# Edge sums fetched by node in the last update of a graph kernel, and adding scatters moved one stage on

### What is the reference?

```python
# network 0, end of each layer (h starts as x)
hag = segment_sum(msg, dst, n)
h = silu(typed_linear(hag, ntype, Wa))
h = h * alpha + x * (1.0 - alpha)
h = layernorm(h) * g + b
...
x = layernorm(x + (h @ ff_w + ff_b))
# network 1
edge_emb = edge_attr @ We + be
edge_agg = segment_sum(edge_emb, dst, n)
x_comb = concat([x, edge_agg], -1)
neigh = segment_sum(x_comb[src], dst, n)
x = layernorm(x + relu((x_comb + neigh) @ W1 + b1) @ W2 + b2)
```

### Which lines change?

In the last `update` only the 136 attention numbers are gathered by slot. The running sums are viewed as rows of 8 numbers, so that an index (times 33, plus 17 for the edge part) can point inside a row; VectorE makes both index tables at the start. After the 40 gathers, GpSimd gathers the 128 edge numbers by node with 25 more, straight into `edges` in SBUF, which `first_rows` reads. `h_slots` keeps node rows alone, and its stores wait only for the rows. The 14 scatters of this stage are issued in `first_rows`, after its 25 gathers of 128 numbers a row, and are awaited at its end. `edges` lies in memory that was the tile `a`, now part of `wide`, and two buffers of `messages` move into `wide` too.

```diff
-          "qkv1": range(204, 240), "tab1": range(240, 362), "att1": range(362, 378), "upd1": range(378, TILES)}
+          "qkv1": range(204, 240), "tab1": range(240, 362), "att1": range(362, 378), "upd1": range(0), "open": range(378, TILES)}
...
-        got = [s.sb(f"got{u}", [P, J, OWN]) for u in range(4)]
+        got = [s.sb(f"got{u}", [P, J, V]) for u in range(4)]
...
+        placed = s.sem("placed")
+        if edges is None:
+            sums, sum_at, edge_at = D.att_sums[l], K.end_slot, None
+        else:
+            sums = D.att_sums[l].rearrange("e (c d) -> (e c) d", d=HEADS)
+            sum_at, edge_at = s.sb("sum_at", [P, SLOTS], I32), s.sb("edge_at", [P, NT], I32)
...
-            for k in range(n):
-                if store:
-                    sp.wait_ge(fetched[k], 16 * J)
-                    sp.dma_start(out[k][:, :, P:2 * P], got[k % 4][:, :, V:OWN]).then_inc(edges_out[k % 4], 16)
             if store:
-                for u in range(4):
-                    sp.wait_ge(edges_out[u], 16 * len(range(u, n, 4)))
                 for k in range(n):
                     sp.wait_ge(graded, k + 1)
-                    sp.dma_start(out[k][:, :, 0:P], hx[:, part(k), 0:P]).then_inc(stored, 16)
+                    sp.dma_start(out[k], hx[:, part(k), 0:P]).then_inc(stored, 16)
...
+            if edges is not None:
+                pool.wait_ge(placed, 3)
             for k in range(n):
                 if k >= 4:
                     pool.wait_ge(scaled, k - 3)
-                    if store:
-                        pool.wait_ge(edges_out[k % 4], 16 * (k // 4))
                 for t in range(k * J, k * J + J):
-                    nc.gpsimd.indirect_dma_start(got[k % 4][:, t % J, :], None, D.att_sums[l],
-                                                 bass.IndirectOffsetOnAxis(ap=K.end_slot[:, t:t + 1], axis=0)).then_inc(fetched[k], 16)
+                    nc.gpsimd.indirect_dma_start(got[k % 4][:, t % J, :], None, sums,
+                                                 bass.IndirectOffsetOnAxis(ap=sum_at[:, t:t + 1], axis=0)).then_inc(fetched[k], 16)
+            if edges is not None:
+                for t in range(NT):
+                    nc.gpsimd.indirect_dma_start(edges[:, t, :], None, sums,
+                                                 bass.IndirectOffsetOnAxis(ap=edge_at[:, t:t + 1], axis=0)).then_inc(edges_in, 16)
             count_tiles(nc, K, D, pool, turns, turned_in)
             await_tiles(pool, turns, turned_in)
+            if edges is not None:
+                pool.wait_ge(edges_in, 16 * NT)
...
+            def place_rows():
+                if edges is not None:
+                    whole = (V + P) // HEADS
+                    nc.vector.tensor_scalar(sum_at[:, :], K.end_slot[:, :], whole, None, ALU.mult).then_inc(placed, 1)
+                    nc.vector.tensor_scalar(edge_at[:, :], K.end[:, :], whole, None, ALU.mult).then_inc(placed, 1)
+                    dve.wait_ge(placed, 2)
+                    nc.vector.tensor_scalar(edge_at[:, :], edge_at[:, :], V // HEADS, None, ALU.add).then_inc(placed, 1)
... first_rows:
-                    nc.gpsimd.indirect_dma_start(pair_rows[:, t, :], None, D.h_slots,
+                    nc.gpsimd.indirect_dma_start(h_rows[:, t, :], None, D.h_slots,
                                                  bass.IndirectOffsetOnAxis(ap=K.slot[:, t:t + 1], axis=0)).then_inc(rows_in[k], 16)
+            count_tiles(nc, K, D, pool, turns, counts_in)
+            await_tiles(pool, turns, counts_in)
...
-                dve.wait_ge(rows_in[k], 16 * m)
-                nc.vector.tensor_tensor(scaled[u][:, 0:m, :], pair_rows[:, tiles(k), P:2 * P],
+                nc.vector.tensor_tensor(scaled[u][:, 0:m, :], edges[:, tiles(k), :],
```

More of the change, by code:

```diff
@@ L669, in _, with update @@
                                            pri[:, :].unsqueeze(2).broadcast_to([P, RELS, QUAD]), ALU.mult, ALU.mult).then_inc(w_scaled, 1)
-def update(nc, K, D, l, hx, store, next_w, turns):
+def update(nc, K, D, l, hx, store, next_w, turns, edges):
     n = SLOTS // J
@@ L679, in update @@
     V = P + HEADS
-    OWN = V + (P if store else 0)
     with Stage(nc, f"upd{l}") as s:
@@ L701, in update @@
         turned_in = [s.sem(f"turned_in{k}") for k in range(BLOCKS)]
+        placed = s.sem("placed")
[4 more added lines that the diff above has]
+            sum_at, edge_at = s.sb("sum_at", [P, SLOTS], I32), s.sb("edge_at", [P, NT], I32)
         out = D.h_slots.rearrange("(k j p) d -> k p j d", p=P, j=J)
-        edges_out = [s.sem(f"edges_out{u}") for u in range(4)]
+        edges_in = s.sem("edges_in")
         block = s.block()
@@ L869, in grade @@
                                         ALU.add).then_inc(graded, 1)
+            place_rows()
             scale(0)
@@ L884, in _, with first_rows @@
                 grade(k)
-def first_rows(nc, K, D, tag, x, out):
+def first_rows(nc, K, D, tag, x, out, edges, turns):
     with Stage(nc, tag) as s:
@@ L899, in first_rows @@
             s.sem(x) for x in ("held", "e_turned", "e_copied", "x_turned", "x_copied", "joined", "kept"))
+        counts_in = [s.sem(f"counts_in{k}") for k in range(BLOCKS)]
         ff, we, we_turned, w_top, w_low, w_edge = (s.sb(x, [P, P]) for x in ("ff", "we", "we_turned", "w_top", "w_low", "w_edge"))
@@ L903, in first_rows @@
         marked, widened, biased = s.sem("marked"), s.sem("widened"), s.sem("biased")
-        pair_rows = s.sb("pair_rows", [P, NT, 2 * P])
+        h_rows = s.sb("h_rows", [P, NT, P])
         h_turn, e_turn, x_turn = ([s.sb(f"{x}{u}", [P, W]) for u in range(2)] for x in ("h_turn", "e_turn", "x_turn"))
@@ L948, in settle @@
                 for j in range(m):
-                    last = nc.tensor.transpose(h_flip[:, j * P:(j + 1) * P], pair_rows[:, k * J + j, 0:P], K.ident[:, :])
+                    last = nc.tensor.transpose(h_flip[:, j * P:(j + 1) * P], h_rows[:, k * J + j, :], K.ident[:, :])
                 last.then_inc(h_turned, 1)
@@ L2329, in _, with messages @@
                         nc.vector.tensor_scalar(normal[:, whole(c)], sums[:, whole(c)], off[:, 1:2], None, ALU.add).then_inc(moved, 1)
-def messages(nc, K, D, tag, down):
+def messages(nc, K, D, tag, down, room):
     RR, RS, RO = 8, 8, 6
@@ L2357, in messages @@
         run = [s.sb(f"run{u}", [P, W]) for u in range(2)]
-        out = [s.sb(f"out{k}", [P, J, P]) for k in range(RO)]
+        out = [room[:, k * W:(k + 1) * W].rearrange("p (j d) -> p j d", j=J) for k in range(2)] + [s.sb(f"out{k}", [P, J, P]) for k in range(2, RO)]
         pu = [s.ps(f"pu{k}") for k in range(2)]
@@ L2557, in build @@
     D.qkv = dram("qkv", (SLOTS * P, 3 * P))
-    D.h_slots = dram("h_slots", (SLOTS * P, 2 * P))
+    D.h_slots = dram("h_slots", (SLOTS * P, P))
     D.hidden = dram("hidden", (P, EP // 2))
@@ L2577, in build @@
         constants(nc, K)
+        wide = sb("wide", [P, (WINDOWS + 1) * P])
+        a = wide[:, 0:NP]
+        edge_rows = a.rearrange("p (t d) -> p t d", d=P)
         with ExitStack() as inner:
-            wide = sb("wide", [P, (WINDOWS + 1) * P], st=inner)
             hx = sb("hx", [P, SLOTS, ROW], st=inner)
@@ L2603, in build @@
                 w = sb("w1", [P, NTYPES, 3 * P], st=table) if l == 0 else None
-                update(nc, K, D, l, hx, l == LAYERS - 1, w, COUNTS[f"upd{l}"])
+                update(nc, K, D, l, hx, l == LAYERS - 1, w, COUNTS[f"upd{l}"], edge_rows if l == LAYERS - 1 else None)
             nc.clear_and_free_semaphores([K.weights, K.cleared, K.wiped, K.chunked])
             nc.all_engine_barrier(sem_only=True)
-        a, b, c = sb("a", [P, NP]), sb("b", [P, NP], F32R), sb("c", [P, NP])
+        b, c = sb("b", [P, NP], F32R), sb("c", [P, NP])
         x = sb("x", [P, NT, P])
@@ L2614, in build @@
                 rows = sb("y_rows", [P, NT, P], st=first_sums)
-                first_rows(nc, K, D, "open", x, rows)
+                first_rows(nc, K, D, "open", x, rows, edge_rows, COUNTS["open"])
                 adjacency(nc, K, D, "nb", rows, c, a, b, relu_bias=D.L1_gnn_b1, prepare=(up, *down),
@@ L2618, in build @@
             next_rows(nc, K, D, "mid", x, cols=c, weight=D.L1_gnn_W2, through=up, dram=D.rows)
-            messages(nc, K, D, "msg", down)
+            messages(nc, K, D, "msg", down, wide[:, NP:])
         K.isd, diagonal = sb("isd", [P, NP]), sb("diagonal", [P, P])
```

### Where does the old version spend its time?

How to read it: one execution, slowest core, us unless ns; L and a number is a source line. 1 busy time by engine, 2 the same in 40 slices (tenths; PEclk the granted TensorE clock), 3 DMA queues, 4 the chain that set the end, 5 groups by cost and what they waited for, 6 DMA issues and landing times. The chain is left out here.

```text
span 3165.0 us, 51293 instructions
## 1 busy us (share of the span) xinstructions
PE 2398.3 (76%) x14692; PEld 1849.4 (58%) x14692; DVE 1987.4 (63%) x4496; ACT 1495.4 (47%) x3063; POOL 1997.0 (63%) x1899
## 2 busy tenths in 40 slices
PE   1678894888886477886778888444869999996886
PEld 1455663666665344654678777434655666664775
DVE  6764444777776574443677777473437888886344
ACT  0133443777776343443455555342434555553444
POOL 5467886777777677886777777573017777774000
PEclk9975557999999575655899999756879999997898
DMA  9959996777766458999798888564826666662753
GB/s 296 243 213 400 388 394 209 205 206 200 206 199 164 93 107 334 397 371 315 229 282 274 280 278 276 159 139 148 241 81 180 192 193 194 194 193 82 264 189 115
DMA packets 510327, 721.75 MB, mean 228 GB/s; under 512 B 123693, under 2 KB 393716, under 8 KB 484192
## 3 DMA queue, kind: packets, MB, share of 16 engines
q1 hardware_dynamic: 223840, 427.67, 39.2%
q0 software_dynamic: 107568, 158.76, 20.5%
q10 hardware_dynamic: 178656, 132.04, 13.1%
HBM read 334.61 MB, written 383.69 MB: 227 GB/s over the span
## 5 line engine op out<-in xcount | busy, mean ns | idle before, releaser
L1728 POOL DMA_INDIRECT att_rows<-table,kvrow x784 | 745.6, 951 | 263.7 <-issue 233.6
L2395 POOL DMA_INDIRECT msg_rows<-rows,msg_src x392 | 384.1, 980 | 259.3 <-DMA msg_src<-in_src_pt 140.1
L1464 POOL DMA_INDIRECT matrix<-count,place x294 | 460.8, 1567 | 89.5 <-issue 89.5
L1751 PE MATMUL att_pq<-wide,att_near 128*128 x1568 | 338.6, 299 | 184.4 <-DVE att_prod L1976 97.7
L1530 DVE COPY tab_part<-tab_bank 128x512 f32<-128x512 f32 x400 | 257.5, 686 | 315.6 <-DMA table<-tab_part 270.0
L1751 PEld LDWEIGHTS att_pq<-wide,att_near 128*128 128x128 f32 x1568 | 249.9, 200 | 214.9 <-issue 212.7
L1577 PE MATMUL tab_bank<-wk,tab_kv 32*128 32x256 f32 x1600 | 335.2, 638 | 44.4 <-DVE tab_part L1530 42.8
L1549 ACT ACTIVATE tab_part<-tab_bank 128x512 f32<-128x512 f32 x400 | 217.1, 594 | 286.7 <-DMA table<-tab_part 251.2
L1753 PE MATMUL att_pq<-wide,att_far 128*128 x1568 | 318.2, 286 | 0.0
L1577 PE MATMUL tab_bank<-wv,tab_kv 32*128 32x256 f32 x1600 | 306.2, 573 | 0.0
L1976 DVE TENSOR_TENSOR att_prod<-att_rows,att_pq 128x512 f32<-128x512 f32 x196 | 134.3, 685 | 222.7 <-DMA att_rows<-table,kvrow 222.1
(11 more groups left out here) (465 smaller groups left out, 5510.6 us busy)
## 6 DMA issues: line engine op xcount, KB each, us to landing
table<-tab_part SPq DMA_DIRECT2D x200, 1024.0 KB
att_sums<-att_out ACTq DMA_DIRECT2D x98, 528.0 KB
gcn_cells<-matrix SPq DMA_DIRECT2D x50, 808.0 KB
att_sums<-att_out ACTq DMA_DIRECT2D x98, 272.0 KB
att_message<-in_ea_rows SPq DMA_DIRECT2D x98, 256.0 KB
msg_hidden<-hidden SPq DMA_DIRECT2D x196, 128.0 KB
sums<-msg_out ACTq DMA_DIRECT2D x98, 256.0 KB
nb_cells<-matrix SPq DMA_DIRECT2D x25, 808.0 KB
```

What stands on the lines that cost most here:

```text
L1464: nc.gpsimd.indirect_dma_start(D.matrix, place, K.count[:, col:col + 1], None, compute_op=ALU.add).then_inc(added[b % BLOCKS], 16)
L1728: nc.gpsimd.indirect_dma_start(rows[g % RR][:, j, :], None, D.table, bass.IndirectOffsetOnAxis(ap=K.kvrow[:, t:t + 1], axis=0)).then_inc(r ...
L1751: nc.tensor.matmul(pq[g % 2][:, j * P:(j + 1) * P], near[g % RE][:, j, :], queries[:, bass.ds(window[j], 1), :].rearrange("p t d -> p (t d ...
L2395: nc.gpsimd.indirect_dma_start(rows[g % RR][:, j, :], None, D.rows, bass.IndirectOffsetOnAxis(ap=src[:, t:t + 1], axis=0)).then_inc(rows_i ...
```

### What were the times without the change?

| | us |
|---|---|
| time, median of 3 runs | 3175.02 (3174.38 to 3177.94) |
| span of the profiled execution | 3165.0 |
| busy PE / DVE / ACT / GpSimd (POOL) | 2398.3 / 1987.4 / 1495.4 / 1997.0 |
| gathers of the last update begin | 2053.28 |
| gathers of the next stage begin | 2154.52 |
| the stage with the adjacency product begins | 2217.70 |

### Did it help?

New time over old: 1.0036, so close to no change.

The changed kernel takes 3185.48 us (3182.56 to 3190.76, 6 runs) against 3175.79 us before (3173.62 to 3177.94, 6 runs): ratio 1.0036, 95% interval 1.0025 to 1.0048. It is 9.7 us slower; 12 us faster was forecast.

A forecast was written before the change was run, and what follows sets the result against it. The prediction took the kernel, where the change acts, to be bounded by GpSimd's gather stream and then a landing, not arithmetic. Minus 13 us in the update plus 1 in the next stage gave 3163 us, range 3154 to 3177.

The forecast's parts named there:

- The update gets 13 us shorter: Last update: scatters and ten edge stores out, 25 gathers in, so the next stage starts at about 2141, 13 us sooner.
- scatters and stores drain together in a tail of 18 us: End of the last update: some 18 us are a tail in which both kinds of transfer drain together.
- The forecast's estimate for the new update: Last update: GpSimd issues until about 2137, then 3 us to land and 2 us of stage change.
- its sum of 2137, 3 and 2: Last update: end of GpSimd's issue, landing and stage change, given as a next-stage start at about 2141.
- Fourteen scatters take 26 us and land in about 3, so GpSimd ends level with the arithmetic: Stage after the update: fourteen scatters at 1.87 us fit GpSimd's idle 29.70 us, ending 1 to 2 us later at worst.
- The median of 3.4 us: Scatters of the last update before the change: median landing time, against 20.0 us for the slowest.
- Idle time of GpSimd (29.70 us): Stage after the update: GpSimd was idle for its last 29.70 us, so scatters there cost nearly nothing.
- The way to slower named ahead: Stage after the update: scatters need 20 us to land behind next-stage loads, giving back 18 us, 3180 us; slower 0.08.

### Why was the prediction wrong?

**The main cause.** One scatter, that of the last tile of 128 edges, which is padding alone, lands some 20 us after its issue in both kernels, and the change moved it from the end of the update to the end of the next stage. Before, it landed after 20.0 us while the other 13 took 5.6 at most; after, 22.0 against 3.8, with the DMA engines idle. The update lost the tail (101.2 to 87.2 us) and the next stage got it (63.2 to 81.6 us); with 4.3 us more in a later stage that makes 8.7 of the measured 9.7 us. All but one of this tile's 128 equal pairs are added into dummy cells. With these cells laid 196 bytes apart instead of 2, its scatter lands within 3.6 us and the next stage takes 63.2 us again; the time falls to 0.9973 of the kernel before on the same chip, where the change alone, in runs of its own, had 1.0036.

**"The update gets 13 us shorter": the size was right, the reason not.** It got 14.0 us shorter. The reason given was that scatters and stores drain together in a tail of 18 us. But in the kernel before with only the cells laid apart, scatters and stores still stood side by side, and the update took 85.4 us, with 1.9 us of wait for the stores instead of 18.0. The shared traffic was not slow; one scatter was, and the stores beside it. So the 14 us were not saved by the new way of fetching, which costs 2.0 us in the update when both kernels have the cells apart (87.4 against 85.4 us): the 25 new gathers keep GpSimd for 33.2 us where the 14 scatters took 27.4, and of these 5.8 us the 40 narrower gathers (50.1 against 51.8 us) and the seam (4.05 against 6.17 us of idle time) win 3.8 back. The forecast's estimate for the new update, GpSimd busy until some 84 us after its first gather and then 5 us of landing and stage change, was close: 83.0 and 4.17 us were measured (its sum of 2137, 3 and 2 is 2142, not 2141). The Trainium skill, "DMA: Bandwidth & Descriptors", section "Specifications", says that transfers under 512 bytes are done as read-modify-write. That would fit adds of 2 bytes, but all 14 scatters consist of these, and of them only the one with 127 adds into neighbouring cells was slow; no run here shows the read-modify-write itself.

**"Fourteen scatters take 26 us and land in about 3, so GpSimd ends level with the arithmetic": this step failed.** The issue is right (2182.93 to 2209.2 us, 26 us). The landing was not 3 us but 22.0, so the scatters ended with 21.54 us of idle GpSimd behind them and cost 18.4 us, not 1 to 2. The median of 3.4 us was taken for the new place and the maximum of 20.0 us for an effect of the old one; asking the old trace for the 14 scatters one by one would have shown that the maximum is the last one, with the 13 before it, under the same stores, at 5.6 us or less. Idle time of GpSimd (29.70 us) was a sound reserve for 26 us of issue, but not for 26 plus a landing of 22.

**The way to slower named ahead** (the scatters again need 20 us to land, 3180 us) is what happened in its number, but not its reason: the loads of the next stage were through by then. It put 18 us on this; 18.4 were measured. The forecast gave slower a chance of 0.08 and ended its range at 3177 us, below the time of this way.

**What no step foresaw: 4.3 us in the message stage.** This later stage gathers a row for every edge, by its source. It takes 534.6 to 540.7 us in the four traces with the change and 530.9 to 532.2 in the five without, its 392 gathers taking 995 to 1010 ns in the mean instead of 979 to 980. Even with the slow column cured, the change therefore costs 8.8 us (3154.46 against 3145.65 us). Neither 25 more gathers ahead of it (531.2 us), nor two store buffers moved (532.2), nor the changed SBUF layout of that stage as a whole (530.9), nor the place of the DRAM tensor that it reads (534.6 with the old place restored in the changed kernel) accounts for it. Why GpSimd issues these gathers more slowly there stays open; the changed instruction streams were not tried by themselves.

### What carries over to other kernels?

When a tail ends a stage, ask which single transfer it is and whether it is slow by its place or by itself: of the transfers of one line, look at the last and at the others apart, not at median and maximum. A slow transfer that is moved takes its time along; the stage that receives it needs idle time for its issue and its landing. Issuing it early did not hide it whole: with it first instead of last the stage still took 70.3 us, 7 more than with the cells apart. Where many small adds go to dummy cells, spread those cells: here a change of one line, without the change studied, made the kernel before faster (0.9942 of its time).

### What did the hardware show?

- 128 adding writes of 2 bytes, 127 of them into cells 2 bytes apart, took 20.0 to 22.0 us to land; with 196 bytes between the cells 3.6 us at most. (22.0 - 3.6) / 127 is 0.14 us for each. Only these two distances were tried, so what it is about the near cells that costs the time stays open.
- Beside the tile that is all padding, one other has some (48 of its 128 pairs); its scatter is issued in the stage that builds the second relation table. From its first gather to the first gather of the stage behind it, that stage takes 305.0 to 306.0 us in the three traces with neighbouring cells and 300.3 to 300.4 in the six with the cells apart, though no arithmetic there changed. In the three, ScalarE waits once for 5.4 to 7.0 us on a plain store of the table, within 20 us of the issue of that scatter; in the six no such wait is over 3.0 us.
- While the slow scatter of the all-padding tile landed, almost nothing moved: the DMA engines of the changed kernel showed a share of 0.00 between 2211 and 2230 us. A wait on a landing can be long with idle engines, so their busy share does not show it.
- Plain stores issued beside it waited too: 18.0 us in the kernel before, and 1.9 us once the cells lay apart.
